# A third buffer for the turned values, and the halves of a context one step sooner, in a fused perceiver layer on eight cores

## The diff under test

V gets a third buffer (the region grows by 256 words per partition for what V now takes). The high halves move from one step after their context to the same step, behind it, and the low halves from two steps after to one, where they now come ahead of the key and softmax work of that step. The zero point of piece 3 moves from step 5 to step 4, and the parts of feed-forward pair 2 are spread over steps 2 to 6 instead of 2 to 5, so that its maxima come behind the zero point of piece 2 in step 3 and not ahead of it in step 2.

```diff
-        REGION = 22272
+        REGION = 22528
...
-        V = a.take([2, 2, NT, HD])
+        V = a.take([3, 2, NT, HD])
...
-        CONTEXT_STEP, HIGH_STEP, LOW_STEP = (18, 21), (19, 22), (20, 23)
+        CONTEXT_STEP, HIGH_STEP, LOW_STEP = (18, 21), (18, 21), (19, 22)
...
-        POINT_STEP = {3: 2, 5: 3, 6: 4, 8: 5, 10: 6, 12: 7, 14: 8, 16: 9, 18: 10, 20: 11, 22: 12, 23: 13, 25: 14}
+        POINT_STEP = {3: 2, 4: 3, 6: 4, 8: 5, 10: 6, 12: 7, 14: 8, 16: 9, 18: 10, 20: 11, 22: 12, 23: 13, 25: 14}
...
-        FF_PART_STEP = {2: (2, (0, 1)), 3: (2, (2, 3)), 4: (2, (4,)), 5: (2, (5, 6)),
+        FF_PART_STEP = {2: (2, (0,)), 3: (2, (1, 2)), 4: (2, (3,)), 5: (2, (4, 5)), 6: (2, (6,)),
...
-                            mm = pe.matmul(context_bank(j)[:, kv * REP:(kv + 1) * REP, q], V[at, p % 2, kv, q],
+                            mm = pe.matmul(context_bank(j)[:, kv * REP:(kv + 1) * REP, q], V[at, p % 3, kv, q],
...
                 for pair in range(PAIRS):
                     since = s - PAIR_STEPS * pair
+                    if since in LOW_STEP:
+                        context_low(pair, LOW_STEP.index(since))
                     if since == TURN_KEY_STEP:
                         turn_key(pair)
                     if since == SOFTMAX_1_STEP:
                         softmax_1(pair)
                     if since == SOFTMAX_2_STEP:
                         softmax_2(pair)
-                    if since in LOW_STEP:
-                        context_low(pair, LOW_STEP.index(since))
...
             def values_turned(p):
                 act.wait_ge(v_tr, p + 1)
-                wait(act, c_done, ROUNDS * (p - 1))
-                act.activation(V[:, p % 2].rearrange("p m q c -> p (m q c)"), ps[:, V_BANK], ACT.Copy).then_inc(v_ready, 1)
+                wait(act, c_done, ROUNDS * (p - 2))
+                act.activation(V[:, p % 3].rearrange("p m q c -> p (m q c)"), ps[:, V_BANK], ACT.Copy).then_inc(v_ready, 1)
```

## What the kernel has to compute

```python
x = x + xattn(layernorm(x), ctx_4096, Wq, bq, Wk, bk)          # 257 context rows of 512 per sequence
x = x + attn(layernorm(x), scales, qw_q, qw_k, qw_v, qw_o)     # 32 heads, 8 key/value heads of 128, causal, rope
x = x + ffn(layernorm(x), w_gate, w_up, w_down)                # 1376 wide, operands quantised in blocks of 32

def attn(h, ...):
    w = (qw - 8) * repeat(scales, 128, axis=0)                 # 4-bit weights
    q, k, v = h @ w_q, h @ w_k, h @ w_v
    q, k = rope(q), rope(k)
    p = softmax(where(causal, q @ k.T / sqrt(128), -big))      # per sequence of 32 tokens
    return (p @ v) @ w_o
```

## The kernel as it stood

| | |
|---|---|
| time, three runs | 241.72, 241.61, 238.8 us (median 241.61) |
| profiled execution | 241.48 us, span of its slowest core 239.7 us |
| spans of the 8 cores | 234.8 to 239.7 us |
| VectorE busy | 193.3 us (81%) |
| TensorE busy (matmul) | 178.9 us (75%) |
| ScalarE busy | 157.5 us (66%) |
| steps of the projections | about 61 to 155 us of the span |
| output heads | about 153 to 205 us |
| granted TensorE clock by core | 0.832 to 0.949 of full |

### One profiled run, no edit

How to read it: one execution, slowest core, us unless ns; L and a number is a source line. 1 busy time by engine, 2 the same in 40 slices (tenths; PEclk the granted TensorE clock), 3 DMA queues, 4 the chain that set the end, 5 groups by cost and what they waited for, 6 DMA issues and landing times.

```text
span 239.7 us, 4292 instructions; the slowest of 8 cores (234.8 to 239.7 us)
## 1 busy us (share of the span) xinstructions
PE 178.9 (75%) x1651; PEld 115.1 (48%) x1651; DVE 193.3 (81%) x319; ACT 157.5 (66%) x375; POOL 26.0 (11%) x41
## 2 busy tenths in 40 slices
PE   0319898966659468866985796499968699999964
PEld 0218694222326345543663564367836557644431
DVE  0899794657379999999999949978689896788991
ACT  2330621102898999999998499668599799853421
POOL 0200000030110000000010002000000000021860
PEclk9999999799985999999999599955899999999979
DMA  5999999959799679399258268990599606000002
GB/s 145 251 348 278 329 323 326 316 132 141 223 196 254 130 143 275 64 257 143 49 88 132 47 96 139 142 151 3 87 208 202 112 0 123 1 0 3 0 0 88
DMA packets 27587, 35.60 MB, mean 149 GB/s; under 512 B 18472, under 2 KB 18856, under 8 KB 27568
## 3 DMA queue, kind: packets, MB, share of 16 engines
q1 hardware_dynamic: 24688, 24.85, 36.7%
q0 software_dynamic: 2880, 10.49, 28.0%
HBM read 40.97 MB, written 0.52 MB: 173 GB/s over the span
## 4 chain that ended last, share of the span: by engine, by line
DVE 42%; PE 17%; SPq 14%; DMA 12%; ACT 9%; issue 5%; POOL 1%; DVEq 0%; ACTq 0%
DVE region L856 7%; DMA region<-ctx 6%; PE ps L573 6%; SPq L359 5%; DVE FI L714 4%; DVE region L899 4%; DVE WR L751 3%; DMA WR<-pieces 3%; SPq L361 3%; PE ps L538 3%; ACT ps L1071 3%; DVE FM L707 3%; PE ps L472 3%; ACT ps L1131 2%; SPq L349 2%
## 5 line engine op out<-in xcount | busy, mean ns | idle before, releaser
L499 PE MATMUL ps<-lnT,WR 128*128 128x256 f16 x384 | 57.1, 289 | 23.7 <-ACT ps L1071 16.3
L1071 ACT ACTIVATE ps<-ps,RQ 128x256 f32<-128x256 f32 x144 | 57.9, 544 | 4.8 <-PE ps L499 4.2
L499 PEld LDWEIGHTS ps<-lnT,WR 128*128 128x128 f16 x384 | 34.5, 102 | 45.0 <-ACT ps L1071 32.8
L1131 ACT ACTIVATE ps<-ps,RO 128x256 f32<-128x256 f32 x98 | 37.3, 570 | 4.6 <-PE ps L573 4.4
L573 PE MATMUL ps<-region,WR 128*128 128x256 f16 x256 | 35.2, 287 | 5.3 <-ACT ps L1131 2.5
L573 PEld LDWEIGHTS ps<-region,WR 128*128 128x128 f16 x256 | 23.8, 101 | 15.6 <-issue 8.8
L1190 POOL DMA_DIRECT2D WR<-pieces x20 | 11.2, 563 | 128.5 <-PE ps L499 79.4
L1086 ACT ACTIVATE region<-ps,SQ 128x256 f32<-128x256 f32 x48 | 22.4, 571 | 0.1
L856 DVE TENSOR_TENSOR region<-region,CT 128x512 f32<-128x512 f32 x32 | 20.6, 688 | 0.0
L714 DVE TENSOR_TENSOR FI<-FA,FI 128x1408 f16<-128x1408 f32 x12 | 19.2, 1619 | 0.1
L1024 ACT ACTIVATE FT<-FA 128x1408 bf16<-128x1408 bf16 x12 | 17.3, 1442 | 0.8 <-DMA FA<-ff 0.8
(11 more groups left out here) (117 smaller groups left out, 263.2 us busy)
## 6 DMA issues: line engine op xcount, KB each, us to landing
WR<-pieces POOLq DMA_DIRECT2D x20, 512.0 KB, 6.9
FA<-ff SPq DMA_DIRECT2D x12, 704.0 KB, 9.1
region<-ctx_t SPq DMA_DIRECT2D x8, 514.0 KB, 17.9
region<-ctx SPq DMA_DIRECT2D x8, 512.0 KB, 15.2
WR<-wq_t SPq DMA_DIRECT2D x1, 1024.0 KB, 13.1
WR<-wk SPq DMA_DIRECT2D x1, 1024.0 KB, 14.5
X<-x SPq DMA_DIRECT2D x1, 512.0 KB, 5.0
out<-region SPq DMA_DIRECT2D x2, 256.0 KB, 2.1
```

Of the source, the lines that this page charges most:

```text
L499: mm = pe.matmul(ps[:, PROJECT_BANK[b], m * TOK:(m + 1) * TOK], w, lnT[:, z, g], start=(g == 0 and m == 0 and z == 0), stop=(z == 1), skip ...
L1071: ins = act.activation(at, at, ACT.Identity, scale=RQ[:, g, 2 * u + m:2 * u + m + 1])
L1131: ins = act.activation(at, at, ACT.Identity, scale=RO[:, h, n:n + 1])
```

## Timing with the edit

Run time went down by 0.97%.

| | before | after |
|---|---|---|
| time, median of 20 runs each | 240.75 us (238.67 to 242.41) | 238.32 us (236.17 to 240.62) |
| profiled execution | 241.48 us | 238.3 us |
| span of its slowest core | 239.7 us | 236.5 us |
| VectorE, ScalarE busy | 193.3, 157.5 us | 193.4, 157.5 us |
| forecast | | 236.5 us (233.3 to 239.8) |

The ratio of after to before is 0.9903, with a 95% interval of 0.9881 to 0.9926: a gain of 2.4 us, clear of the noise, in the forecast range, and half of the 5 us that I had forecast. Faster by over 2% had been given 0.50; what came, within 2%, 0.46. The forecast started from 241.6 us, the median of three runs; twenty give 240.75. The medians take in every execution, while ratios use only those in the faster of two states that the program shows, so the two can differ a little.

What follows compares the result with a forecast made beforehand. VectorE, the fuller engine, was taken as the bound, so only its idle time could be won: 3.1 + 1.3 + 1 = 5.4 us, less a little, about 5 off 241.6, giving 236.5 us, range 233.3 to 239.8.

Steps and rivals of the forecast that it cites:

- nothing is gained where VectorE is full: Through most projection steps VectorE and ScalarE are busy 34.42 and 34.49 of 35 us; only reordering them gains nothing.
- some tenths: At the start: zero points of pieces 2 and 3, ahead of about 3 us of VectorE work, may save tenths of us.
- the slower rival: Late high halves cost VectorE about 1 us in each of five rounds, gaining only 3: 244 us; slower by over 2%: 0.04.
- 3.1 + 1.3 us: VectorE idle time to be won: 3.1 us between 131 and 144 us, about 1.3 us near 160 us.
- the buffer takes both of ScalarE's waits away: Third buffer removes ScalarE's 4.23 and 4.12 us waits at the turned values of pairs 2 and 3.
- the earlier halves TensorE's wait for the low half: Halves one step sooner remove TensorE's wait for VectorE's low half, ahead of its context round; no separate size given.
- 1 us of VectorE's 3.5 us of idle time: Output heads, 160 to 170 us: TensorE, the limit at half clock, comes earlier, perhaps at a higher clock, winning 1 us.

## Looking back

### Why the prediction was right in direction and twice too large in size

**The main cause of the measured gain is that VectorE idles less in the last projection steps and the first two heads: between its 12th and 16th zero point (counting from one) its idle time fell by 2.3 us (3.3 to 1.0, mean of eight cores), because the third buffer and the earlier halves together open a loop in which ScalarE, TensorE and VectorE waited for each other.** That part of the work went from 28.0 to 25.7 us, and the time fell by 2.4 us, from 240.75 to 238.32 us, ratio 0.9903 (0.9881 to 0.9926). The ten pieces' work before it kept its length (72.6 and 72.8 us), as did the heads from the 17th zero point on (32.3 and 32.3 us). Between the 16th and the 17th, in heads 2 to 7, the trace of after is 0.9 us shorter (13.3 to 12.4), but so, by 0.8 us, is that of a kernel in which only the zero points and feed-forward parts were moved, and its time stayed (1.0013). With the third buffer alone the part took 26.7 and 26.3 us and the kernel 0.9841 and 0.9908 of the time before in two sets of runs; with the halves alone 26.9 us and 0.9898; with both, but the zero points left where they were, 25.7 us and 0.9890.

**Right: nothing is gained where VectorE is full.** The forecast counted only VectorE's idle time. The earlier zero points let ScalarE reach its first copy of turned values 2.4 us sooner (27.5 instead of 29.9 us after the first rescale, medians of eight cores), and with them alone the kernel took 1.0013 (0.997 to 1.0055) of the time before. The "some tenths" that I allowed them are not seen.

**Right: the slower rival was weak, but not empty.** Low halves ahead of the key and softmax work were to cost 1 us in each of five rounds if the high half came late. It does come late, by 0.45 and 0.65 us at the first and third low halves of the slowest core; over eight cores the third waits 0.5 us on average. And there were three such rounds, not five: of the eight rounds only three have their low half in the steps, where the order was changed, and the other five stand in the heads, where it was not. At 1 us each they would have cost 3 us, no more than the gain that it set against them.

**Wrong in size: the terms for VectorE's idle time, 3.1 + 1.3 us.** I took them from one core, the slowest. There VectorE idled 8.1 us between its 12th and 17th zero point; the mean of the eight cores was 5.8, at the second low half 2.6 instead of 3.07 us and at the fourth 0.75 instead of 1.34. Up to the 16th zero point the mean idle time fell from 3.3 to 1.0 us, that is by 2.3 where I had put 4.4: there was less to win, and the low halves, moved up against their high halves, brought back part of it (0.5 us at the third).

**Right about the pair, too simple about the buffer: alone it does not clear the first wait.** I wrote that the buffer takes both of ScalarE's waits away and the earlier halves TensorE's wait for the low half. By name they do. But with the buffer alone TensorE still waited for the first low half of VectorE (1.47 us on one core), ScalarE then waited 1.78 us for a projection, and VectorE still idled 2.1 and 1.7 us on average at the second low half, in two sets of runs. It was a loop of three engines: ScalarE for TensorE, TensorE for VectorE, VectorE for ScalarE. Only the earlier halves open it there; with them alone that idle time is zero on all cores, and the first of ScalarE's waits is 0.59 us even with two buffers. The buffer opens the loop at pair 3, where the halves alone leave a wait of 1.1 to 3.3 us. VectorE's mean idle time up to its 16th zero point was 3.3 us before, 2.1 us with the halves alone, 2.1 and 1.7 us with the buffer alone and 1.0 us with both.

**Not shown: the heads.** I counted 1 us of VectorE's 3.5 us of idle time from TensorE coming sooner, perhaps at a higher clock (0.7 of the 3.5 us had been counted in the 1.3 us already); VectorE's idle time there fell by 0.8 us (2.4 to 1.7). But with only the zero points and feed-forward parts moved it was 1.7 us as well, at an unchanged time, so this term has no gain that can be put down to the change. What the clock does there can be read. The 128 small matmuls of the last scores took 3.66 us before on the core that I read, in a stretch with a granted clock of 0.52, the lower level (1.2 GHz), and VectorE then waited 2.03 us for them. In the kernel after they took 2.11 us on the same core at a clock of 1.00, the upper level (2.4 GHz), and VectorE did not wait. Stretches of that core, before and then after (bounds, length, busy of each engine, clock):

```profile
165.90:169.60 3.70, 3.70 (x130) 3.30 (x130) 1.77 (x2) 0.92 (x3) 0.00 (x0) 0.52 0.02 4
```

```profile
160.97:163.10 2.13, 2.13 (x130) 1.89 (x130) 2.13 (x3) 1.66 (x5) 0.00 (x0) 1.00 0.00 0
```

But on core 3 of the kernel after the clock was again 0.53 and the scores took 3.55 us, and one core of the kernel with only the zero points moved had 2.11 us at a clock of 1.00, so the change doesn't secure this and isn't needed for it. Just before the low stretch on the core of before, TensorE had waited 2.22 us for a low half (at 155.91 us). The Trainium skill, page "TensorE: Matmul & The Clock Gate", section "What's actually happening", has it that the throttled state is the default and activity releases it; the rows agree in that the lower clock came behind a wait of TensorE. That the one causes the other was not tried.

What VectorE still waits for in the heads: TensorE waits 1.1 us (core 3 of after) at the second context of the heads for a low half that stands on VectorE behind a softmax, and VectorE then waits 1.32 us for the scores. With the scores moved ahead of that context the kernel took 0.9954 of the time before instead of 0.9903, and VectorE's idle time there rose from 1.7 to 2.6 us.

The step that failed is thus the sizing: idle time of the slowest core of one execution, counted in full, as if opening a loop left no new wait. The terms of 3.1 and 1.3 us came to 2.3 us, and the 1 us for the heads is not shown. That 2.3 us of the steps meet 2.4 us of the time is no proof to the tenth: the first is one execution each with a standard error of about 0.4 us for the difference, the second the slowest of eight cores over 20 runs with an interval of 1.8 to 2.9 us.

### What to carry to other kernels

When an engine waits for a buffer, ask what the releaser itself is waiting for: with another buffer the wait can return under another name one instruction later, as it did here (4.2 us for a context became 1.8 us for a projection). Follow the wait round until it meets the engine that sets the time, and count only what that engine idles. The Trainium skill, page "Perfetto Trace Analysis", section "Optimization Strategy", says to find the gaps of the engine to be optimised and what releases them; the traces here agree, and add that the gap should be read on all cores (8.1 us on the slowest, 5.8 on the mean) and that a stage between two marks of unchanged order compares kernels more finely than their times do. It wants a control: heads 2 to 7 came out 0.8 us shorter in a kernel whose heads and time were unchanged.

### What the runs showed that I had not expected

From the 2nd to the 12th zero point VectorE took 72.6 to 72.8 us, mean of eight cores, in all eight profiled executions, whatever had been moved: here the full engine hid every reordering, its own and that of the others.

With the scores of pair 3 one head sooner than in the change, TensorE did 127 of their 128 matmuls and then stood, on five of eight cores, for 1.1 to 3.85 us before the last one, where the trace shows nothing that it waited for. TensorE of that kernel, core 2, timeline:

```profile
156.30 2.09 PE L524 MATMUL ps<-region 64*32 64x128 f32 x127
162.23 0.42 PE L524 MATMUL ps<-region 64*32 64x128 f32 x1 [3.85 <-issue]
```

One packet of the instruction queue falls into this gap, between 159 and 160 us, on this core and on core 0, which stood as long. In the 1.10 us gap of core 3 there is none. The kernel after shows such a stall too, of 2.33 us, on its slowest core at 118.9 us. They go with the moved zero points and feed-forward parts: between 60 and 205 us, stalls of over 1 us with nothing waited for, all in runs of scores, stand on five of eight cores of the kernel after, on six with the zero points and feed-forward parts moved alone and on all eight with the scores sooner as well, but on one core of the kernel before and on none of the four executions with the buffer, the halves or both alone. Late instructions would fit; no run tried it, and what the stalls cost was not measured.
